# Key and value projection as three float32r products, and two PSUM banks for the last sums, in a decoder layer on one core

### What is the reference?

```python
def _L0_attn_ref(x, wq, bq, wk, bk, wv, bv, wo, bo):
    Q = _heads(x @ wq.T + bq, B, S)
    K = _heads(x @ wk.T + bk, B, S)
    V = _heads(x @ wv.T + bv, B, S)
    Q = jax.nn.elu(Q) + 1.0
    K = jax.nn.elu(K) + 1.0
    KV = jnp.einsum('bhsd,bhse->bhde', K, V)
    ...
    return out @ wo.T + bo

x = x + _L0_attn_ref(_layernorm(x), ...)
x = x + _L0_xattn_ref(_layernorm(x), ctx_2048, ctx_2048, mask, ...)
x = x + _L0_ffn_ref(_layernorm(x), ...)
```

### What was edited?

The normalised, transposed tile is now held three times: xn1h, a float32r copy (ScalarE, `xn1_high`); xn1l, what it leaves of the float32 value (VectorE, `xn1_low`); and xn1T as before, for the queries. The weights are split once at the start into wkv_hi (ScalarE) and wkv_lo (VectorE); the float32 weights are loaded into w_stage, and SP waits for the split before it loads FFN weights there. `project_kv` is six float32r products instead of two float32 ones. The copy to xn1T waits for the low part and stands one step later on ScalarE, behind `v_block`.

At the end the copies alternate between banks LG and TX, the sums of pairs 1, 2 and 3, 4 stand together behind the residual of their iteration, GpSimd no longer adds the last pair: VectorE adds its two halves straight to the residual (`add_both`), ahead of the sum of pair 6. The store of tile 13 goes out from ScalarE's queue, that of tile 12 from SP's.

Beside this: key_off is bf16 (BIG is a value that bf16 holds), the mask counts in w_out, some semaphores are merged (slots_ready and starts_ready into table_ready, ids_ready into consts_p), lgs and pe8 serve both batches of the routing in less space.

```diff
-MIDDLE_SUMS = {15: (1,), 16: (3,)}
-END_SUMS = {14: (0,), 15: (2,), 16: (4,), 17: (5, 6, 7)}
+END_SUMS = {14: (0,), 15: (1, 2), 16: (3, 4), 17: (5, 6)}
...
-            key_off = sb_attn("key_off", [P, TILES, S])
+            key_off = sb_attn("key_off", [P, TILES, S], BF16)
+            wkv_hi = sb_attn("wkv_hi", [P, KC, 2 * D], F32R)
+        SUMS = (LG, TX)
...
+            sp.wait_ge(sm["consts_v"], 3)
             next_weights(0, 0)
...
             def project_kv(t):
-                pe.wait_ge(sm["xn1T_ready"], t + 1)
+                pe.wait_ge(sm["xn1h_ready"], t + 1)
                 if isinstance(t, int) and t == 0:
-                    pe.wait_ge(sm["w_kv"], 16 * KC)
+                    pe.wait_ge(sm["wkv_hi_ready"], 1)
                 for k in range(KC):
-                    mm = T.matmul(ps[:, A2, :], xn1T[:, k, :], wkv[:, k, :], start=(k == 0), stop=(k == KC - 1))
+                    T.matmul(ps[:, A2, :], xn1h[:, k, :], wkv_hi[:, k, :], start=(k == 0), stop=False)
+                if isinstance(t, int) and t == 0:
+                    pe.wait_ge(sm["consts_v"], 3)
+                for k in range(KC):
+                    T.matmul(ps[:, A2, :], xn1h[:, k, :], wkv_lo[:, k, :], start=False, stop=False)
+                pe.wait_ge(sm["xn1l_ready"], t + 1)
+                for k in range(KC):
+                    mm = T.matmul(ps[:, A2, :], xn1l[:, k, :], wkv_hi[:, k, :], start=False, stop=(k == KC - 1))
                 mm.then_inc(sm["kv_mm"], 1)
...
+            def xn1_high(t):
+                act.wait_ge(sm["xn1T_mm"], t + 1)
+                wait(act, sm["kv_mm"], t)
+                A.activation(xn1h[:, :, :].rearrange("p c t -> p (c t)"), ps[:, A0, 0:D], ACT.Copy).then_inc(sm["xn1h_ready"], 1)
             def copy_xn1T(t):
-                act.wait_ge(sm["xn1T_mm"], t + 1)
+                act.wait_ge(sm["xn1l_ready"], t + 1)
...
+            act.wait_ge(sm["w_kv"], 16 * KC)
+            A.activation(wkv_hi[:, :, :].rearrange("p k d -> p (k d)"), wkv[:, :, :].rearrange("p k d -> p (k d)"), ACT.Copy
+                         ).then_inc(sm["wkv_hi_ready"], 1)
...
             def sum_to_bank(k):
                 act.wait_ge(sm["ysum_ready"], k + 1)
-                wait(act, sm["comb_ready"], k)
-                A.activation(ps[:, LG, :].rearrange("p (n d) -> p n d", n=2), yg[:, k, :, 0, :], ACT.Copy).then_inc(sm["ycopy_ready"], 1)
+                act.wait_ge(sm["s_xl_ready"], TILES)
+                wait(act, sm["comb_ready"], k - 1)
+                A.activation(ps[:, SUMS[k % 2], :].rearrange("p (n d) -> p n d", n=2), yg[:, k, :, 0, :], ACT.Copy).then_inc(sm["ycopy_ready"], 1)
...
+            def xn1_low(t):
+                v.wait_ge(sm["xn1h_ready"], t + 1)
+                V.tensor_tensor(xn1l[:, :, :].rearrange("p c t -> p (c t)"), ps[:, A0, 0:D],
+                                xn1h[:, :, :].rearrange("p c t -> p (c t)").bitcast(F32), ALU.subtract).then_inc(sm["xn1l_ready"], 1)
...
+            def add_both(k):
+                v.wait_ge(sm[f"y_in{k}"], 16)
+                both = x_all[:, 2 * k:2 * k + 2, :]
+                v.wait_ge(sm["x3_ready"], 2 * k + 2)
+                chained(V.tensor_tensor(both, yg[:, k, :, 0, :], both, ALU.add))
+                V.tensor_tensor(both, yg[:, k, :, 1, :], both, ALU.add).then_inc(sm["comb_ready"], 1)
```

More of the change, by code:

```diff
@@ L69 @@
 DEN_EPS = 1e-8
-BIG = float(np.finfo(np.float32).max)
+BIG = float(2.0 ** 127 * (2.0 - 2.0 ** -7))
 def wait(eng, sem, count):
@@ L194, in sb_proj @@
                 return projections.enter_context(nc.sbuf_tensor(name, shape, dt))
-            wkv = sb_proj("wkv", [P, KC, 2 * D])
+            wkv_lo = sb_proj("wkv_lo", [P, KC, 2 * D], F32R)
             wq = sb_proj("wq", [P, KC, D])
@@ L222, in build @@
         e_hh = sb("e_hh", [HC, 2, 2, P], F32R)
+        row0_i = sb("row0_i", [1, SLOT_TILES], I32)
+        slot_ei = sb("slot_ei", [1, SLOT_TILES], I32)
+        slot_rev = sb("slot_rev", [P, SLOT_TILES])
         with ExitStack() as attention:
@@ L366, in _ @@
             sp.dma_start(bo[:, :], bcast(a["bo"], D)).then_inc(sm["w_out"], 16)
-            sp.dma_start(mask_u8[:, :, :], a["mask"]).then_inc(sm["mask_in"], 16)
+            sp.dma_start(mask_u8[:, :, :], a["mask"]).then_inc(sm["w_out"], 16)
             sp.dma_start(ctxT[:, 0, :, :], ctx_d[:, 0, :, :]).then_inc(sm["ctx_in0"], 16)
@@ L442, in _ @@
                 load_y(k)
-            for k in range(PAIRS - 1):
-                store_out(2 * k, 2)
-            store_out(TILES - 2, 1)
-            store_out(TILES - 1, 1)
+            for k in range(PAIRS - 2):
+                store_out(2 * k, 2, k + 1)
+            store_out(TILES - 2, 2, PAIRS - 1)
+            store_out(TILES - 4, 1, PAIRS)
             sp.wait_ge(sm["stored"], 16 * (PAIRS + 1))
@@ L582, in sum_y @@
                 nc.gpsimd.tensor_tensor(yg[:, k, :, 0, :], yg[:, k, :, 0, :], yg[:, k, :, 1, :], ALU.add).then_inc(sm["ysum_ready"], 1)
-            for k in range(PAIRS):
+            for k in range(PAIRS - 1):
                 sum_y(k)
@@ L1148, in body @@
                 if has(t, 1):
+                    xn1_high(t + 1)
+                if has(t, -1):
+                    v_block(t - 1, 1 - q)
+                if has(t, 1):
                     copy_xn1T(t + 1)
                 if has(t, -1):
-                    v_block(t - 1, 1 - q)
                     scale_q2(t - 1)
@@ L1306, in _ @@
                     shared_x_high(t + 1, (t + 1) % 2)
-                for k in MIDDLE_SUMS.get(t, ()):
-                    sum_to_bank(k)
                 if t - 1 < TILES:
@@ L1585, in slot_table @@
                                                op0=ALU.mult, op1=ALU.add))
-                V.tensor_scalar(row0_i[:, I], row0[0:1, 0:n], float(ZERO_ROW), None, ALU.min).then_inc(sm["starts_ready"], 1)
+                V.tensor_scalar(row0_i[:, I], row0[0:1, 0:n], float(ZERO_ROW), None, ALU.min).then_inc(sm["table_ready"], 1)
             def cross_constants():
-                v.wait_ge(sm["mask_in"], 16)
+                v.wait_ge(sm["w_out"], 16 * W_OUT)
                 for h in range(2):
@@ L1604, in body @@
                     ln1_stats(t + 2)
+                if has(t, 1):
+                    xn1_low(t + 1)
                 routed = isinstance(t, int) and t == TILES - 1
@@ L1647, in _ @@
             ln1_norm(0)
+            v.wait_ge(sm["wkv_hi_ready"], 1)
+            V.tensor_tensor(wkv_lo[:, :, :].rearrange("p k d -> p (k d)"), wkv[:, :, :].rearrange("p k d -> p (k d)"),
+                            wkv_hi[:, :, :].rearrange("p k d -> p (k d)").bitcast(F32), ALU.subtract).then_inc(sm["consts_v"], 1)
             v.wait_ge(sm["b_kv"], 16)
@@ L1844, in _ @@
                     shared_x_low(t + 1, (t + 1) % 2)
-                for k in MIDDLE_SUMS.get(t, ()):
-                    combine(k)
                 if t < TILES:
@@ L1852, in _ @@
                 for k in END_SUMS.get(t, ()):
+                    if k == PAIRS - 2:
+                        add_both(PAIRS - 1)
                     combine(k)
```

50 lines of the change are left out of this document (27 added, 23 removed).

### What did one profiled run look like?

One profiled execution on the slowest core, in us unless ns is written; L12 is line 12 of the kernel. 1 busy time (PEld: TensorE's weight loads), 2 busy tenths in 40 slices (PEclk: granted clock), 3 DMA queues, 4 the chain that ended last, 5 costly groups with the idle time before them and its releaser, 6 DMA issues.

```text
span 390.7 us, 11888 instructions
## 1 busy us (share of the span) xinstructions
PE 358.0 (92%) x3858; PEld 306.6 (78%) x3858; DVE 275.0 (70%) x904; ACT 213.2 (55%) x554; POOL 226.3 (58%) x263
## 2 busy tenths in 40 slices
PE   7789999999999999999988796999989999999962
PEld 5556778778787787878767786989879999999961
DVE  2757787778777787776887566996666766766562
ACT  2235667667766767567656243333446666665441
POOL 1247678876688776886666544445344444444272
PEclk9999999999999999999999699999999999999985
DMA  7922012220222101210000111124355334431395
GB/s 228 379 77 60 19 45 60 60 60 5 60 58 58 43 15 58 58 58 15 2 1 10 49 56 48 64 70 139 124 167 154 132 118 133 122 127 71 96 395 209
DMA packets 22014, 36.15 MB, mean 93 GB/s; under 512 B 2929, under 2 KB 15857, under 8 KB 21969
## 3 DMA queue, kind: packets, MB, share of 16 engines
q1 hardware_dynamic: 18128, 25.59, 21.1%
q0 software_dynamic: 3408, 9.39, 6.4%
q10 hardware_dynamic: 432, 0.59, 0.6%
HBM read 22.88 MB, written 12.69 MB: 91 GB/s over the span
## 4 chain that ended last, share of the span: by engine, by line
PE 65%; DVE 12%; ACT 10%; issue 7%; DMA 2%; POOL 1%; another core or an unknown queue 1%; ACTq 0%; DVEq 0%; POOLq 0%; SPq 0%
PE ps L838 23%; PE ps L606 8%; PE ps L735 4%; PE ps L653 4%; PE ps L707 4%; PE ps L682 3%; PE ps L615 3%; PE ps L640 2%; PE ps L672 2%; PE ps L974 2%; PE ps L959 2%; ACT w_hi L1095 2%; ACT q L1051 2%; PE ps L668 2%; ACT x_send L1098 2%
## 5 line engine op out<-in xcount | busy, mean ns | idle before, releaser
L573 POOL DMA_INDIRECT y_rows<-e_y,out_row x39 | 37.4, 959 | 48.1 <-ACT e_y L1270 46.4
L516 POOL DMA_INDIRECT xs_rows<-x_send,pos x32 | 31.1, 972 | 30.6 <-DVE s_h L1672 17.2
L499 POOL TENSOR_TENSOR w_lo<-w_stage,w_hi 128x852 f32 (+1 forms) x14 | 28.0, 2000 | 20.9 <-ACT w_hi L1095 19.8
L485 POOL TENSOR_TENSOR bias_t<-alibi,key_off 128x1024 f32<-128x1024 f32 x16 | 37.8, 2360 | 0.0
L492 POOL TENSOR_TENSOR sc<-sc,smax 128x1024 f32<-128x1024 f32 x16 | 30.4, 1902 | 6.6 <-DVE smax L1419 6.6
L606 PE MATMUL ps<-wkv,xn1T 128*128 128x512 f32 x64 | 31.7, 619 | 0.5 <-ACT xn1T L1087 0.5
L1762 DVE SCALAR_TENSOR_TENSOR e_gg<-e_th,ps 128x176 f32<-128x176 f32 x39 | 13.2, 338 | 25.5 <-ACT e_th L1259 22.1
L838 PE MATMUL ps<-w_hi,xh 128*128 x78 | 27.3, 350 | 1.2 <-issue 0.5
L458 POOL TENSOR_TENSOR st<-mv,eps 128x1 f32<-128x1 f32 x32 | 6.9, 216 | 35.5 <-DVE mv L1402 23.1
L838 PE MATMUL ps<-w_hi,e_hh 88*128 x78 | 25.4, 325 | 0.3 <-DVE e_hl L1773 0.3
L838 PE MATMUL ps<-w_hi,s_xh 128*128 128x352 f32 x64 | 22.9, 358 | 2.9 <-DVE s_xl L1658 2.9
(11 more groups left out here) (224 smaller groups left out, 1179.6 us busy)
## 6 DMA issues: line engine op xcount, KB each, us to landing
w_stage<-in_w_ffn_dram SPq DMA_DIRECT2D x14, 426.0 KB, 3.4
xs<-xs_rows SPq DMA_DIRECT2D x39, 130.5 KB
yg<-y_rows SPq DMA_DIRECT2D x8, 512.0 KB, 7.4
ctxT<-in_ctxT_dram SPq DMA_DIRECT2D x16, 128.0 KB, 2.1
out_dram<-x_all SPq DMA_DIRECT2D x7, 256.0 KB, 4.8
x_all<-in_x_dram SPq DMA_DIRECT2D x1, 1280.0 KB, 10.1
xs_rows<-zeros SPq DMA_DIRECT2D x9, 130.5 KB, 7.0
y_rows<-e_y,out_row POOLq DMA_INDIRECT x39
```

The lines of the kernel that those rows point to most:

```text
L485: nc.gpsimd.tensor_tensor(bias_t[:, :].rearrange("p (h k) -> p h k", h=HEADS), alibi[:, :].rearrange("p (h k) -> p h k", h=HEADS), ko, ALU ...
L499: nc.gpsimd.tensor_tensor(w_lo[:, cols], w_stage[:, half, :], w_hi[:, cols].bitcast(F32), ALU.subtract).then_inc(sm["w_lo_ready"], 1)
L516: nc.gpsimd.indirect_dma_start(out=xs_d[:, :], out_offset=bass.IndirectOffsetOnAxis(ap=pos[:, t, r:r + 1], axis=0), in_=x_send[:, t, :], i ...
L573: nc.gpsimd.indirect_dma_start(out=y_d[:, :], out_offset=bass.IndirectOffsetOnAxis(ap=out_row[:, i:i + 1], axis=0), in_=e_y[:, q, :], in_o ...
```

### How long did it take before?

| | us |
|---|---|
| median of three runs (lowest, highest) | 394.32 (393.88, 396.61) |
| the profiled execution | 392.55 |
| its span in the profile | 390.7 |
| TensorE busy | 358.0 (92%) |
| VectorE busy | 275.0 (70%) |
| GpSimd busy | 226.3 (58%) |
| ScalarE busy | 213.2 (55%) |
| key and value projection, L606, 64 passes | 31.7 |
| share of the chain that ended last, L606 | 8% |

### What did the forecast say?

TensorE was taken to bound the steady attention tile (busy 12.26 of 12.41 us). Start -0.3, projection -6.9 (14 x 0.49) and end -1.5 sum to -8.7 us: 394.32 to 385.6 us, range 382 to 391.

### Faster or slower?

Faster: a run takes 1.0% less time than it did.

| | before | changed kernel |
|---|---|---|
| median, first measurement | 394.66 us (4 runs, 393.88 to 396.61) | 390.49 us (4 runs, 389.04 to 391.78) |
| ratio, three measurements | | 0.9897 [0.9858, 0.9935], 0.9894 [0.9852, 0.9937], 0.9876 [0.9832, 0.9920] |
| profiled execution (span) | 392.55 us (390.7) | 389.04 us (387.2) |

The change gains 4.2 us here, 1.0 to 1.2% over the three measurements, a little under half of the 8.7 us forecast. The difference of the two profiled executions splits into five stretches that need no interpretation; each is the distance of two starts in a timeline (VectorE's first and 16th key bias, ScalarE's last tanh of the shared expert ahead of the routed slots, ScalarE's tanh of the last slot, the span's end; a slot is one of the 39 blocks of rows that the routed experts work through).

What follows compares the result with a forecast made beforehand.

Steps and rivals of the forecast that it cites:

- -0.49 us a tile: Key and value projection on TensorE: six float32r products of 1.42 us replace four float32 passes of 1.91.
- The chain: Steady attention tile: the chain of waits between projections runs almost wholly through TensorE, with 1.91 us of projection in it.
- The two hops: ScalarE's high copy (0.39 us) and VectorE's low part (0.42) stay hidden in a steady tile; 0.48 cover left before the transposes.
- What is late next: Steady tile: VectorE's key bias row stays put, leaving 0.04 us cover at the query bias; faster projection gains nothing.
- Start: Weight split and first tiles: +0.15 at the first key bias, 0.4 earlier next tile; together -0.3 us, ends +0.6 and -0.6.
- bias_t: GpSimd's addition reading key_off in bf16: kept at the present 2.36 us, neither cost nor gain below that.
- Rival 2: GpSimd's bias_t grows with the bf16 operand and delays VectorE's kf; at 3.4 us, 398.6 us in all; chance 0.07.
- End: Last tile's scores to the last stores: -1.5 us in all, ends -2.4 and +1.3.
- -0.75: Kernel's end: the second sum stands behind s_h of tile 15, passed on by TensorE to the last residual, -0.75 us.
- -0.6: Behind the last residual: 2.9 us of sums and additions where three sums with two waits take 3.5.
- rival 1: ScalarE's added copy eats half the gain in the attention tiles: 0.25 us a tile lost, 389.1 us; chance 0.13.
- Rival 3: Projection: float32r at 512 columns costs a float32 pass each, 2.87 us for 1.91, 406 us in all; chance 0.03.

Runs made afterwards that it cites:

- ten_products: Changed kernel with each of the four products that take a low part made twice; every steady tile 13.02 us.
- double_hops: Changed kernel with the high-part copy and the low-part subtraction each made a second time into an unused place; steady tile 12.35 us, +0.26.
- two_products: Changed kernel with only the two products of the high parts in keys and values, copies and waits kept; steady tile 11.96 us on average.
- after_again: The changed kernel once more, unedited; 388.47 us, ratio 0.9894.
- projection_only: Changed kernel with the end of the kernel before; 389.43 us, ratio 0.9907.
- sp_one: Changed kernel with both halves of the last pair in one 256 KB store from SyncE's queue; 390.56 us, ratio 0.9879.
- sp_two: Changed kernel with the very last store moved from ScalarE's queue to SyncE's, as two stores; 389.48 us, ratio 0.9828.
- before_again: The kernel before once more, unedited, for a second profile; 393.11 us.
- three_edits: Changed kernel: tile 0's low part before bias additions, o2T copy before FFN weight split, last two pairs both added on VectorE; 393.36 us, ratio 0.9979.
- before_bf16_mask: Kernel before with the mask offsets (key_off) alone in bfloat16; attention loop 178.81 us, against 178.68 and 178.70 in the profiles of before.
- stores_late: Changed kernel with SyncE's stores of results held until the last load of expert results has landed; profiled end at 388.3 us for 387.2.

### Why was the prediction wrong, step by step?

- **The step that failed** is "-0.49 us a tile": 1.91 taken as the length of what goes, 1.42 as what comes. 1.91 is a length on the chain, from the first product's release (98.43) to the last one's modelled end (100.35), and has in it both the 0.10 that a group costs once and 0.09 more than the distance to the next group's start; 1.42 is six times a distance between starts, with neither. The mechanism was right, this term was mis-sized. Like for like it is 1.82 and 1.50, -0.32. The distance itself was right (0.236 forecast, 0.235 measured, 0.233 in ten_products). Float32's own starts gave the number that was wanted: four steps of 0.43, 1.72 against 1.41, -0.31.
- **The chain** of before doesn't run almost wholly through TensorE, as the prediction reads it: for 3.3 of the tile's 12.41 us (103.21 to 106.50) it goes over ScalarE, from the query bias to the o2T copy. TensorE is busy all the same (12.26 us a tile), and ScalarE's row starts at the end of the query projection, so it moves with a shorter projection; the forecast was not hurt by this.
- Over the 14 tiles the gain is 171.52 - 167.29 = 4.2 us and not 6.9: 0.32 in each tile of the loop's steady part, none from the fourth key bias to the fifth (12.51 and 12.52), 0.66 from the second to the third. With about -0.9 at the end (below) and nothing shown at the start that makes 5.1, where the three measurements gave 4.17, 4.64 and 5.15.
- The Trainium skill ("FP8 and Floating Point Precision", TensorE Precision Notes) counts four passes for a float32 product. The trace agrees with that order of cost: a float32 product of 512 columns takes 0.86 (two of the pieces of 0.43), 3.7 times the 0.235 of a float32r product. By that count, with one pass for a float32r product, an estimate for the change is three quarters of 1.72, 1.29 us and -0.43; measured are 1.41 and -0.31.
- **The two hops** (the high copy and the low part) were right: hidden, with 0.41 us left ahead of the transposes (0.48 forecast); double_hops used the cover up and lost 0.26.
- **What is late next** was right and did not come into play: a bound at a tile of 11.92 was forecast, two_products stops at 11.96, and the key bias stands in VectorE's row. Had the price been the forecast one, the tile would just have reached that bound.
- **Start**: -0.3 forecast, +0.48 in the first profile. The low part runs 0.14 later than forecast (8.21 for 8.07; the bias lands 0.13 later than in before), and the larger part is the third pair: it stands alone behind the low part, and from the low part's end to the key bias 0.83 us pass (8.63 to 9.46) where the forecast took 0.5, again without what a group costs once. Over the profiles with the clock at 1.00 there, the first key bias stands 5.0 to 5.9 us behind the first input's landing in kernels with the changed start (the changed kernel, after_again, projection_only, sp_one, sp_two), 5.39 and 5.40 in before and before_again: neither a gain nor a loss is shown. The step to the second key bias gained nothing (7.16 to 7.20).
- **bias_t** was taken at 2.36 and takes 2.14, off the path. Rival 2 had the sign of the duration wrong and the mechanism right: three_edits moves bias_t over kf by another way and loses 0.43 a tile. The rule cited in the prediction (the Trainium skill, "SBUF — State Buffer", Who interferes with whom) bears on that: kf 0.94 for 0.43. At the end it had nothing to bite on: GpSimd's last sum was over at 381.10 and the additions took 0.69 each.
- **End**: -1.5 forecast, -1.39 in the first profile, -0.9 over all: from the first load's issue 22.3, 21.4, 21.4 and 22.3 us to the end with the old end (before_bf16_mask the third), 20.9, 21.7, 21.3 and 20.1 with the new. That the first profile comes near the forecast is luck, since the parts were others. The last sum comes 1.8 us earlier (18.8 us and 16.9 us behind that issue on average), where the steps "-0.75" and "-0.6" make 1.35: the last residual (383.20 before) is 0.7 to 2.4 us earlier against that issue, then, in the first profile, 4.0 us pass (379.10 to 383.14) with the wait for the last load in them, in the other three 2.8 to 3.1, near the 2.9 forecast. And 1.0 to 1.2 is lost between the last sum's end and the last store's landing, where -0.15 was forecast.
- **Rivals**: the time (390.49) came out near rival 1's number (389.1), not by its mechanism, since no wait on ScalarE was added. Rival 3's step of 0.48 is excluded by 0.235.
- **The range**: 390.49 lies in it, near the upper bound that was set for rival 1. The lower bound of 382 doesn't follow from the prediction's own ends: -0.6, -7.8 and -2.4 make -10.8, which is 383.5.

### What carries over to other kernels?

When a group of products replaces another, compare starts with starts, in both groups the distance from the first product to what follows: a chain's piece of 1.91 us held 0.2 that does not go away, and multiplied by 14 that was 2.4 us. Before forecasting from one pair of profiles, take a second profile of the old kernel and split both into stretches; those with unchanged code give the spread (here 2 to 3 us) against which a gain of 1% stands. Read the granted clock of each stretch beside its length: in the shared expert's stretch 1.3 us of that spread went with it. And an instruction of GpSimd with free time around it is still not free to move: here it had 0.42 us to the VectorE instruction that it slows down.

### What was not expected of the hardware?

A GpSimd addition of 128x1024 elements with one of its operands in bfloat16 takes 2.14 us, with both in float32 2.36. Where it lies over VectorE's kf (two operands in SBUF) that one takes 0.94 for 0.43 us. At a granted clock of 1.00 a float32r product of 512 columns costs 0.235 us and a float32 product of the same shape 0.86 (two records of 0.43), so three of the first are 0.82 of the second; a group costs 0.1 us once on top, with either type. The same steps of the routed experts took 91.2 to 94.6 us from profile to profile. With the new end (stores_late apart) the last store lands 3.26 to 3.48 us behind the last sum, from either queue, with the old end 2.22 to 2.23.
